# Query stage of a fused graph layer: order of the first VectorE operations, and place of the second M piece on TensorE

**Profiler page.** One profiled execution on the slowest core, in us unless ns is written; L12 is line 12 of the kernel. 1 busy time (PEld: TensorE's weight loads), 2 busy tenths in 40 slices (PEclk: granted clock), 3 DMA queues, 4 the chain that ended last, 5 costly groups with the idle time before them and its releaser, 6 DMA issues.

```text
span 969.3 us, 11240 instructions
## 1 busy us (share of the span) xinstructions
PE 931.0 (96%) x4266; PEld 654.2 (67%) x4266; DVE 587.0 (61%) x1022; ACT 209.6 (22%) x354; POOL 69.2 (7%) x118
## 2 busy tenths in 40 slices
PE   7999999999799999999999999999999999999995
PEld 6565666666465667778778655577877879566663
DVE  2779855652668696635745465555888777672222
ACT  4110222222244343223121101102302121021220
POOL 1110000000000000000000010000000000323231
PEclk9999999999989999999999999999999999999999
DMA  9993400000500231000000199340220309924340
GB/s 282 350 267 98 1 2 1 1 1 2 189 28 21 101 131 48 33 1 33 33 0 33 25 330 363 124 163 16 81 81 17 97 17 340 338 87 135 123 129 30
DMA packets 42884, 100.59 MB, mean 104 GB/s; under 512 B 8004, under 2 KB 18745, under 8 KB 42576
## 3 DMA queue, kind: packets, MB, share of 16 engines
q1 hardware_dynamic: 31360, 63.25, 20.8%
q0 software_dynamic: 4688, 20.87, 6.3%
q10 hardware_dynamic: 6784, 15.75, 4.4%
HBM read 76.59 MB, written 30.15 MB: 110 GB/s over the span
## 4 chain that ended last, share of the span: by engine, by line
PE 65%; DVE 5%; ACT 2%; DMA 1%; issue 1%; POOL 0%; DVEq 0%; ACTq 0%; POOLq 0%
PE ps L942 26%; PE ps L1004 11%; PE ps L144 11%; PE ps L2099 5%; PE ps L2077 5%; PE ps L960 3%; PE ps L2061 1%; PE ps L1945 1%; ACT mem L885 1%; DMA cc_d<-mem 1%; DVE mem L897 1%; DVE top L1549 0%; DMA mem<-cc_d 0%; DVE mem L1546 0%; PE ps L1931 0%
## 5 line engine op out<-in xcount | busy, mean ns | idle before, releaser
L144 PE MATMUL ps<-mem 128*125 128x384 f32 (+1 forms) x960 | 328.0, 494 | 6.3 <-DVE mem L1657 2.0
L144 PEld LDWEIGHTS ps<-mem 128*125 128x125 f32 x960 | 176.9, 189 | 125.8 <-issue 13.3
L942 PE MATMUL ps<-mem 125*128 125x250 f32 x1200 | 256.6, 374 | 2.0 <-DVE mem L1657 1.1
L942 PEld LDWEIGHTS ps<-mem 125*128 125x128 f32 x1200 | 226.7, 189 | 29.8 <-DVE mem L1657 1.7
L1004 PE MATMUL ps<-mem 128*125 128x384 f32 x336 | 112.0, 488 | 0.0
L1004 PEld LDWEIGHTS ps<-mem 128*125 128x125 f32 x336 | 61.8, 187 | 43.9 <-issue 3.0
L885 ACT ACTIVATE mem<-mem,es 125x250 f32<-125x250 f32 x100 | 42.7, 492 | 166.7 <-DVE mem L897 69.1
L2099 PE MATMUL ps<-mem 128*128 x156 | 53.5, 493 | 1.7 <-DVE mem L1845 1.0
L2077 PE MATMUL ps<-mem 128*128 x156 | 52.4, 485 | 0.0
L456 DVE TENSOR_TENSOR mem<-mem 128x2560 f16<-128x2560 f16 (+1 forms) x50 | 50.9, 1080 | 0.0
L911 DVE TENSOR_REDUCE z_part<-mem 125x250 f32<-125x2500 f32 x10 | 45.8, 4577 | 0.1
(11 more groups left out here) (247 smaller groups left out, 887.5 us busy)
## 6 DMA issues: line engine op xcount, KB each, us to landing
mem<-L_ffn_W SPq DMA_DIRECT2D x8, 1152.0 KB, 12.4
mem<-L_gnn_W SPq DMA_DIRECT2D x3, 2304.0 KB, 21.4
x_d<-mem ACTq DMA_DIRECT2D x10, 384.0 KB, 2.4
xa_d<-mem ACTq DMA_DIRECT2D x10, 384.0 KB, 5.1
mem<-x_d POOLq DMA_DIRECT2D x5, 768.0 KB, 9.2
mem<-xa_d SPq DMA_DIRECT2D x10, 384.0 KB, 3.9
mT_d<-mem SPq DMA_DIRECT2D x10, 375.0 KB, 2.6
mem<-mT_d SPq DMA_DIRECT2D x10, 375.0 KB, 6.6
```

What stands on the lines that cost most here:

```text
L144: last = nc.tensor.matmul(ps[:R, bank + a, 0:HALF + a * more], lhs[:, k, :], w[:, k, a * HALF:(a + 1) * HALF + a * more], start=(k == 0), ...
L942: last = nc.tensor.matmul(ps[:, n, k % 2 * 2 * R:(k % 2 + 1) * 2 * R], x_all[:R, j, k * P:(k + 1) * P], att[:R, j, :], start=(j == 0), sto ...
```

**Starting point.**

| what | value |
|---|---|
| median of three runs | 966.49 us |
| profiled execution: its time, and the span of its trace | 970.98 us, 969.3 us |
| TensorE matmuls, whole span | 931.0 us busy, 96% |
| VectorE / ScalarE, whole span | 587.0 us (61%) / 209.6 us (22%) |
| query stage before the graph aggregation (245 to 360 us) | TensorE 102.63 of 115 us busy, VectorE 86.98, ScalarE 43.45 |
| granted TensorE clock, 260 to 265 / 265 to 270 / 270 to 275 / 275 to 280 us | 1.00 / 0.57 / 0.75 / 1.00 |
| load of ksum_row, issued at 252.71 us | 384 KB, 3.5 us to landing |
| load of the bias row, issued at 254.75 us behind Wo's 2304 KB | 384 KB, 12.3 us to landing |

**Task.**

```python
xn = _layernorm(x)                                   # x: 1250 nodes x 768
x = x + gat_two_layers(xn, edges) + mix(xn)          # then an expert layer on top
# mix, the part that matters here:
q, k, v = heads(xn @ Wq + bq), heads(xn @ Wk + bk), heads(xn @ Wv + bv)   # 12 heads of 64
qp = exp(q @ proj - max(q @ proj))                   # per node and head
kv = einsum(kp, v);  k_sum = sum(kp)
ctx = (qp @ kv) / (qp @ k_sum + 1e-6);  mix = ctx @ Wo + bo
# gat_two_layers: every node needs the maximum of e_src over its neighbours
```

**Patch.** On VectorE, the shift of tile 0 goes ahead of the ten additions of the identity (self loops) and of the presence tiles. The shift of tile 1 follows two presence tiles, and the norm of tile 0 follows the other two, both ahead of the first maximum. On TensorE, the second M piece of a tile goes from behind the last quarter's presence pieces to ahead of the last quarter, and ScalarE's copy of it moves ahead of the second half's transposed copy. No instruction is added or removed.

```diff
@@ ScalarE, loop over t
                     for piece in pieces[2:6]:
                         penalty_piece(*piece)
+                    extra(t, 1)
                     if t >= 2:
                         keep_qT(t - 2, 1, 1)
                     for piece in pieces[6:8]:
                         penalty_piece(*piece)
-                    extra(t, 1)
@@ VectorE
+                shift_q(0)
                 for t in range(T):
                     own = counts[:R, t, t * R:(t + 1) * R]
                     nc.vector.tensor_tensor(own, own, ident[:R, :R], ALU.add).then_inc(cnt_l, 1)
                 dve.wait_ge(cnt_l, T)
-                for p in range(4):
+                for p in range(2):
                     presence(p)
-                shift_q(0)
+                shift_q(1)
+                for p in range(2, 4):
+                    presence(p)
+                norm_q(0)
                 made = 4
                 for t in range(1, T):
...
                     if t > 1:
                         norm_q(t - 1)
-                    shift_q(t)
-                    if t == 1:
-                        norm_q(0)
+                    if t > 1:
+                        shift_q(t)
@@ TensorE, project_q, loop over quarters
                         for piece in pieces[2 * quarter:2 * quarter + 2]:
                             presence_piece(*piece)
-                        if quarter == 0:
-                            extra(t, 0)
-                    extra(t, 1)
+                        if quarter in (0, 2):
+                            extra(t, quarter // 2)
                     for piece in pieces[8:]:
                         presence_piece(*piece)
```

**Effect.** New time over old: 0.9923, so faster.

The changed kernel takes 959.74 us, median of four runs (958.28 to 961.56), against 966.88 us for the kernel before, measured again beside it (964.21 to 968.28). The ratio is 0.9923, 95% interval 0.9900 to 0.9946: 7.1 us less. The profiled execution took 961.56 us, its span is 959.8 us.

What follows compares the result with a forecast made beforehand. The prediction took TensorE, 96% busy, to bound the kernel. It summed 4.2 us (transposes' start), 2.9 (clock) and 1.0 (second M piece) to 8.1 us, giving 958.7 us, range 956.2 to 962.5.

Steps and rivals of the forecast that it cites:

- The start of the transposes: First query transposes, query stage: start near 262.5 us instead of 266.66, as norm 0 ends sooner; 4.2 us.
- Moving the first shift ahead of the self loops: VectorE, query stage: ScalarE is free of the first exponential when the first pieces come, about 0.8 us sooner for TensorE.
- The clock: Behind the hole ahead of the first query transposes: with a hole under 1 us no half-clock stretch, about 2.9 us.
- the M move: Second M piece copied during the last quarter: takes away the next projection's two waits, 1.8 us, of which 1.0 counted.
- VectorE's slack: VectorE's shifts have only about 0.7 us of slack at the next projection, so 1.0 of 1.8 us was counted.
- Nothing was given back later: After the query stage: later waits hang on TensorE's own progress, so nearly all of 8.1 us lasts to the end.
- the forecast's way to a slower kernel: ksum_row lands 12.3 us after issue, norm 0 ends at 268.4, hole grows 1.8 us: about 969.5 us; slower, chance 0.03.

**Why the prediction was right, and which term of it was mis-sized.**

The forecast was 958.7 us, from a sum of 8.1 us; the kernel takes 959.74 us against 966.88 before, a ratio of 0.9923 (0.9900 to 0.9946). The mechanism came as forecast; one term of the sum, for the second M piece, was about three times too large. The figures of single terms below are from one profiled execution of each kernel.

**Main cause: norm 0 (the normalising of tile 0) no longer stands behind the first maximum of the graph part.** VectorE takes its instructions in program order. Before, it stood idle for 3.29 us at the first maximum, waiting for ScalarE's penalties, and then reduced for 1.46 us, while the shift of tile 1 could have run (its projection was done at 255.06 us, and VectorE idled from 255.68 to 258.97), and behind it norm 0, for which TensorE's next instruction waited. TensorE idled 4.01 us. With only the first maximum put behind shift 1 and norm 0 the kernel took 961.07 us, ratio 0.9949 (0.9930 to 0.9968); TensorE did not wait ahead of the transposes at all, and the graph aggregation started 7.03 us sooner, of the 7.60 us of the whole change. By the medians that is 6.0 us of 7.1. The Trainium skill, page "TensorE: Matmul & The Clock Gate", section "Architectural detail", calls VectorE's and ScalarE's queues strict FIFO, first in, first out. The trace agrees: VectorE idled 3.29 us with later, ready work behind.

**The start of the transposes** was forecast 4.2 us sooner, and came 4.45 us sooner (19.68 against 15.23 us after the stage's first projection). VectorE's schedule, laid out by the durations of its operations, put the end of norm 0 at 262.4 us; its last operation started at 261.00 us and took 0.96, so it ended at 261.96. Moving the first shift ahead of the self loops, which the forecast counted with the rest, is a small part: with it the aggregation starts 0.22 us sooner than with the maximum alone moved. It starts TensorE's third presence piece 0.69 us sooner (0.8 was forecast), but the transposes only 0.27 us sooner, as TensorE now waits 0.26 us for norm 0, and did not with the maximum alone moved.

**The clock** was forecast at 2.9 us and gave 2.83 between the two profiled executions: six matmul instructions of 384 columns took 4.15 us behind the hole, at a granted clock of 0.57 over 265 to 270 us, and 2.15 us at 1.00 in the changed kernel. That is TensorE at 1.2 GHz in part of the stretch, and then at 2.4. That the hole is the cause is shown by the kernel before with five unused matmuls (ten instructions in the trace, 3.39 us) in the hole: the transposes start at the same moment, the matmuls behind them take 2.15 us, the aggregation starts 2.78 us sooner, and the time falls to 965.37 us (ratio 0.9981, 0.9965 to 0.9998). That is 1.7 us by the medians, and 0.2 to 3.4 by the interval: the 2.83 us are those of one execution, and with the M piece alone moved, the same hole of 4.0 us cost only 4.61 - 3.06 = 1.55 us behind it. That the forecast was so close on this term is in part luck. The same page of the Trainium skill, section "Part 1: The HAM clock gate", says that the throttled state is the default and that activity releases it. The trace agrees (0.57 over the 5 us in which the long wait ended), and so does the run with the hole filled (1.00 over the same 5 us).

**The step that was mis-sized is the M move:** the forecast was that it "takes away the two waits of the next projection for its copy, 1.8 us", of which 1.0 was counted. Both waits went, and it is worth 0.32 to 0.35 us: with only VectorE's order changed the aggregation starts 0.35 us later than in the changed kernel, and from the second quarter behind the first transposes to the aggregation the two kernels with the piece moved take 79.69 us, the four without 80.01 to 80.04. The times alone cannot tell 0.3 us from 1.0: with the M piece alone moved the kernel took 966.67 us (ratio 0.9998, 0.9981 to 1.0015). The forecast put the loss on VectorE's slack, and the loss was elsewhere. The M piece used to stand between two presence pieces of the same tile, and its 1.35 us of TensorE work hid the time in which ScalarE emptied the PSUM bank that the last presence piece writes. With it gone from there, the last piece waits 0.68 us in each of two tiles. Two waits of 0.88 us were swapped for two of 0.68: 0.4 us.

**Nothing was given back later**, as forecast: the lead at the start of the aggregation, 7.60 us, compares with 7.1 us between the medians (5.2 to 9.7 by the interval). Nor did the forecast's way to a slower kernel come: the load of ksum_row landed 3.9 us after its issue, and norm 0 never waited for it.

**What to carry to other kernels.**

On an engine that takes its work in order, look at what stands in front of the operation for which the bottleneck engine waits: here one reduction for another part of the kernel, with a wait of its own, held the bottleneck engine up by 4.17 us directly (19.68 - 15.51), and moving it alone gave 7.03 in the trace and 6.0 by the medians. Count a hole of TensorE at more than its length if the rows behind it are slow (4.15 us for 2.15 us of matmuls); unused matmuls in it show which part is the clock. Before counting a wait that a moved piece of work takes away, ask what that piece hid where it stood.

**What the runs showed of the hardware.**

The price of the clock's fall is not fixed. With a hole of 4.0 us in the same place, six matmul instructions took 4.15 us in the kernel before (granted clock 0.57 from 265 to 270 us) and 3.10 in the kernel with the M piece alone moved (0.66). At a later stage boundary, a hole of 1.98 us in the kernel before was followed by a slow stretch and one of 1.97 us in the changed kernel was not (TensorE's timelines of before, then after):
```profile
610.08 25.15 PE L144 MATMUL ps<-mem 128*125 128x384 f32 x72 [1.98 <-DVE mem L1657]
```
```profile
602.27 23.46 PE L144 MATMUL ps<-mem 128*125 128x384 f32 x72 [1.97 <-DVE mem L1660]
```
The granted clock was 0.83 from 610 to 620 us in the one, and 1.00 from 602 to 612 in the other. In the four other kernels the hole there was 0.91 to 1.50 us, and the 72 instructions took 23.46 us in each. These 1.7 us (25.15 - 23.46) are why the two profiled executions differ by 9.4 us (970.98 and 961.56), more than the medians do. The Trainium skill, page "TensorE: Matmul & The Clock Gate", section "Part 1: The HAM clock gate", says of the slow matmuls at a kernel's start that their number differs from run to run of the same kernel. These pairs show the like behind a wait in mid-kernel, but between kernels that are not the same, so they are no test of it. Why one hole of that length had the fall behind it and the other not, stays open.
